# A decoder block on eight cores: chunk 0's projections in other banks, and quotients by VectorE's reciprocal in place of ScalarE's Ln and Exp with a Newton step

**Trace summary.** One profiled execution on the slowest core, in us unless ns is written; L12 is line 12 of the kernel. 1 busy time (PEld: TensorE's weight loads), 2 busy tenths in 40 slices (PEclk: granted clock), 3 DMA queues, 4 the chain that ended last, 5 costly groups with the idle time before them and its releaser, 6 DMA issues.

```text
span 220.5 us, 2798 instructions; the slowest of 8 cores (203.3 to 220.5 us)
## 1 busy us (share of the span) xinstructions
PE 213.8 (97%) x934; PEld 179.8 (82%) x934; DVE 170.6 (77%) x278; ACT 134.0 (61%) x242; POOL 80.1 (36%) x87
## 2 busy tenths in 40 slices
PE   8799999999999999999999999999999999999994
PEld 6588888788888888888888888888988879879884
DVE  0588899987989896968969498395927589496975
ACT  2337999678786574756967465106997443439440
POOL 1013999331235244270813031031742226514500
PEclk9988888888888888888888888888888899999999
DMA  7999956489889989559697508950559473000103
GB/s 168 281 345 331 330 208 109 101 153 208 196 188 238 225 194 189 109 119 217 140 128 131 129 0 117 285 218 12 178 76 207 98 116 79 0 3 0 48 0 143
DMA packets 8365, 33.16 MB, mean 150 GB/s; under 512 B 928, under 2 KB 1312, under 8 KB 7072
## 3 DMA queue, kind: packets, MB, share of 16 engines
q0 software_dynamic: 2880, 12.85, 33.6%
q1 hardware_dynamic: 5472, 20.15, 29.1%
HBM read 31.95 MB, written 1.05 MB: 150 GB/s over the span
## 4 chain that ended last, share of the span: by engine, by line
PE 76%; DVE 11%; ACT 7%; DMA 3%; issue 1%; POOL 0%; POOLq 0%; ACTq 0%
PE bank L376 22%; PE bank L378 21%; PE bank L377 21%; DMA cw_raw<-in_ctx_wk 3%; PE bank L402 2%; PE bank L412 2%; PE bank L407 2%; PE bank L443 1%; PE bank L450 1%; PE bank L441 1%; DVE grec L1259 1%; PE bank L544 1%; DVE grec L1252 1%; DVE fmix_k L1222 1%; PE bank L430 1%
## 5 line engine op out<-in xcount | busy, mean ns | idle before, releaser
L1393 POOL TENSOR_TENSOR y_lo<-yy,y_hi 128x512 fp32r<-128x512 f32 x7 | 9.0, 1286 | 49.3 <-ACT y_hi L685 49.3
L708 ACT ACTIVATE ring_lo<-ring_raw 128x512 fp32r<-128x512 f32 (+1 forms) x27 | 17.6, 651 | 0.0
L1416 POOL TENSOR_TENSOR rstd<-mv,eps 128x1 f32<-128x1 f32 (+1 forms) x10 | 2.8, 282 | 37.0 <-DVE mv L1016 36.0
L1429 POOL TENSOR_TENSOR x_sb<-x_sb,bias_row 128x512 f32<-128x512 f32 x8 | 14.1, 1773 | 1.1 <-DVE xn L1021 1.1
L376 PE MATMUL bank<-mix_v_hi,ring_hi 128*128 128x512 f32 x32 | 13.9, 436 | 0.4 <-issue 0.4
L378 PE MATMUL bank<-ring_hi,y_lo 128*128 128x512 f32 x32 | 13.9, 433 | 0.0
L378 PE MATMUL bank<-mix_k_hi,ring_lo 128*128 128x512 f32 x32 | 13.9, 433 | 0.0
L377 PE MATMUL bank<-mix_r_lo,ring_hi 128*128 128x512 f32 x32 | 13.9, 433 | 0.0
L376 PE MATMUL bank<-mix_r_hi,ring_hi 128*128 128x512 f32 x32 | 13.8, 433 | 0.0
L377 PE MATMUL bank<-mix_k_lo,ring_hi 128*128 128x512 f32 x32 | 13.8, 433 | 0.0
L378 PE MATMUL bank<-mix_v_hi,ring_lo 128*128 128x512 f32 x32 | 13.8, 433 | 0.0
(11 more groups left out here) (216 smaller groups left out, 705.3 us busy)
## 6 DMA issues: line engine op xcount, KB each, us to landing
ring_raw<-in_w_kvr SPq DMA_DIRECT2D x8, 768.0 KB, 9.9
ring_lo<-in_w_kvr POOLq DMA_DIRECT2D x7, 768.0 KB, 8.3
cw_raw<-in_ctx_wk SPq DMA_DIRECT2D x4, 512.0 KB, 8.1
ring_raw<-in_wo_t SPq DMA_DIRECT2D x8, 256.0 KB, 4.1
ring_lo<-in_wo_t POOLq DMA_DIRECT2D x8, 256.0 KB, 6.9
x_sb<-in_x SPq DMA_DIRECT2D x2, 512.0 KB, 11.4
wqx_raw<-in_xwq SPq DMA_DIRECT2D x2, 512.0 KB, 13.2
wvx_raw<-in_xwv_t SPq DMA_DIRECT2D x1, 1024.0 KB, 10.9
```

The costliest lines, as they stand in the source:

```text
L708: sc.activation(dst, src, ACT.Copy, scale=-1.0).then_inc(done, 1)
L1393: gp.tensor_tensor(dst, src, rounded(hi), ALU.subtract).then_inc(done, 1)
L1429: gp.tensor_tensor(x_sb[:, s, :], x_sb[:, s, :], bias_row[:, :], ALU.add).then_inc(x_biased, 1)
```

**Old kernel.**

| | us |
|---|---|
| time, median of 3 (lowest to highest) | 224.37 (222.25 to 224.83) |
| the profiled execution's own time | 222.44 |
| its span, slowest core (core 7) | 220.5 |
| spans of cores 0 to 3, granted clock 0.99 to 1.00 | 203.3 to 205.8 |
| spans of cores 4 to 7, granted clock 0.86 | 219.3 to 220.5 |
| busy on core 7: TensorE | 213.8 (97%) |
| VectorE | 170.6 (77%) |
| ScalarE | 134.0 (61%) |
| GpSimd | 80.1 (36%) |

**Task.**

```python
# layer 1, on layernorm(x); R, K, V mix each token with a neighbour first
e  = exp(clip(-w * t_rem + K, -20, 10));  eu = exp(clip(U + K, -20, 10))
A  = shift(cumsum(e * V)) + eu * V
B  = shift(cumsum(e)) + eu
x += (sigmoid(R) * (A / B)) @ Wo.T + bo
# layer 2: attention over ctx, with a matrix added to the scores
x += softmax((Q @ K.T + score_matrix) / sqrt(32)) @ V @ Wo.T + bo
# layer 3, on layernorm(x) mixed with the token before
x += sigmoid(xr @ W_r.T) * (square(relu(xk @ W_k.T)) @ W_v.T)
```

**Modification.** The quotient of a chunk is now a reciprocal on VectorE and one product; ScalarE's Ln and Exp and VectorE's Newton step are gone, from the chunks and from the gate. The quotient of the chunk before moves ahead of the clip of ee. The query bias product and chunk 0's three projections go to banks 4 to 7, which held the turned tokens, and the later projections to banks 0 to 3 in a new order. With this, some remainders on VectorE and weight splits on ScalarE move by a few places, and the last tile is cut in two halves where it was cut at 384. Below is the core of the diff.

```diff
--- before.py
+++ after.py
@@ -40,11 +40,10 @@
 MIX = {"k": EPS + 0.3 / 11.0, "v": EPS, "r": EPS / 2.0}
 CLIP_LO, CLIP_HI = math.exp(-20.0), math.exp(10.0)
 SIG_CAP = 2.0 ** 60
-LN_SHIFT = 21
 SCALE = 1.0 / math.sqrt(32.0)
 TABLES = "natural_log_exp_and_others"
 WARM_UP = 14
-LAST_PARTS = (slice(0, 384), slice(384, C))
+LAST_PARTS = (slice(0, C // 2), slice(C // 2, C))
 SLOT = KC * C * 4
 TABLE_COLS = P + T + 5 * HC + 5 * KC
 
...
@@ -227,7 +226,7 @@
 
 
         PARTS = (
-            (("o", 0), ("o", 1), ("kvr", 3, 0), ("kvr", 3, 1), ("kvr", 3, 2)),
+            (("kvr", 2, 2), ("o", 0), ("o", 1), ("kvr", 3, 0), ("kvr", 3, 1), ("kvr", 3, 2)),
             (("kvr", 4, 0), ("kvr", 4, 1), ("kvr", 4, 2), ("o", 2)),
             (("kvr", 5, 0), ("kvr", 5, 1), ("kvr", 5, 2)),
             (("kvr", 6, 0), ("kvr", 6, 1), ("kvr", 6, 2), ("o", 3)),
@@ -238,10 +237,37 @@
         RESTS_P, RESTS_V = (0, 1, 2, 3, 8), (4, 5, 6, 7, 9, 10, 11)
 
         def ring_bank(n):
-            return bank[n % 4]
-
-        def attn_group(m, c):
-            return BQ_GROUP + 1 + 3 * c + "kvr".index(m)
+
+            return bank[n % 4] if n < FIRST_ATTN else bank[(n + 2) % 4]
+
+        def attn_bank(m, c):
+
+            if c == 0:
+                return acc[1 + "kvr".index(m)]
+            if m == "r":
+                return bank[2]
+            return bank[(0, 1, 3)[(2 * (c - 1) + "kv".index(m)) % 3]]
+
+        def attn_left(pe, m, c):
+
+            if c == 0:
+                pe.wait_ge(mix_done, 3 * KC)
+            elif m == "r":
+                if c == 1:
+                    pe.wait_ge(g_rest, 3)
+                else:
+                    pe.wait_ge(r_exp, c)
+            elif m == "v":
+                if c == 1:
+                    pe.wait_ge(g_rest, 2)
+                else:
+                    pe.wait_ge(arg_done, c)
+            elif c == 1:
+                pe.wait_ge(g_rest, 1)
+            elif c == 2:
+                pe.wait_ge(g_rest, 4)
+            else:
+                pe.wait_ge(ev_done, c - 1)
 
         def bank_left(pe, n):
 
@@ -249,16 +275,15 @@
                 pe.wait_ge(key_rest, n + 1)
             elif n < 2 * KC:
                 pe.wait_ge(g_rest, n - KC + 1)
-            elif n == BQ_GROUP:
-                pe.wait_ge(fs_biased, BT)
             elif n < FIRST_VAL:
-                c, m = divmod(n - BQ_GROUP - 1, 3)
-                if m == 0:
-                    pe.wait_ge(arg_done, c + 1)
-                elif m == 1:
-                    pe.wait_ge(ev_done, c + 1)
+                if n == FIRST_VAL - 4:
+                    pe.wait_ge(ev_done, HC - 1)
+                elif n == FIRST_VAL - 3:
+                    pe.wait_ge(arg_done, HC)
+                elif n == FIRST_VAL - 2:
+                    pe.wait_ge(ev_done, HC)
                 else:
-                    pe.wait_ge(r_exp, c + 1)
+                    pe.wait_ge(r_exp, HC)
             elif n < FIRST_SCORE:
                 pe.wait_ge(val_rest, n - FIRST_VAL + 1)
             elif n < FIRST_VO:
@@ -465,27 +490,26 @@
 
                 pe.wait_ge(bq_rest, 1)
                 pe.wait_ge(key_rest, KC)
-                bank_left(pe, BQ_GROUP - 4)
+                pe.wait_ge(mix_done, 3 * KC)
                 for k in range(KC):
-                    last = three(ring_bank(BQ_GROUP)[:, :], (bq_hi[:, k, :], bq_lo[:, k, :]),
+                    last = three(acc[0][:, :], (bq_hi[:, k, :], bq_lo[:, k, :]),
                                  whole(key_hi, key_lo, k), k == 0, k == KC - 1)
                 last.then_inc(bq_proj, 1)
 
             def project(m, c):
-                n = attn_group(m, c)
                 j = "kvr".index(m)
                 if c == 0:
                     pe.wait_ge(first_rest, j + 1)
                 else:
                     pe.wait_ge(kvr_rest[c % RING], kvr_uses(c))
-                bank_left(pe, n - 4)
+                attn_left(pe, m, c)
                 for k in range(KC):
                     if c == 0:
                         done = j * KC + k + 1
                         pe.wait_ge(mixrest_p, sum(n < done for n in RESTS_P))
                         if sum(n < done for n in RESTS_V):
                             pe.wait_ge(mixrest_v, sum(n < done for n in RESTS_V))
-                    last = three(ring_bank(n)[:, :], (ring_hi[c % RING][:, j, k * P:(k + 1) * P],
+                    last = three(attn_bank(m, c)[:, :], (ring_hi[c % RING][:, j, k * P:(k + 1) * P],
                                                       ring_lo[c % RING][:, j, k * P:(k + 1) * P]),
                                  whole(mix_hi[m], mix_lo[m], k), k == 0, k == KC - 1)
                 last.then_inc(proj[m], 1)
@@ -496,8 +520,10 @@
                 r = o_place(c)
                 pe.wait_ge(o_rest[r], o_uses(c))
                 if c == 0:
-                    pe.wait_ge(xt_left, KC)
-                    pe.wait_ge(mix_done, 3 * KC)
+                    pe.wait_ge(fs_biased, BT)
+                    pe.wait_ge(arg_done, 1)
+                    pe.wait_ge(ev_done, 1)
+                    pe.wait_ge(r_exp, 1)
                 for s in range(SUB):
                     if c == HC - 1:
                         pe.wait_ge(y_rest_last, s // HALF + 1)
...
@@ -771,38 +797,18 @@
                 act.wait_ge(proj["r"], c + 1)
                 if c > 0:
                     act.wait_ge(d_done, 2 * c)
-                sc.activation(er[:, :, :], seqs(ring_bank(attn_group("r", c))), ACT.Exp, bias=nbr[:, c:c + 1],
+                sc.activation(er[:, :, :], seqs(attn_bank("r", c)), ACT.Exp, bias=nbr[:, c:c + 1],
                               scale=-MIX["r"]).then_inc(r_exp, 1)
-
-            def reciprocal(c):
-
-                act.wait_ge(d_done, 2 * c + 2)
-                act.wait_ge(consts_set, 5)
-                if c > 0:
-                    act.wait_ge(y_done, 3 * c)
-                sc.activation(rc[:, :, :], ss[c % 2][:, :, 0:T], ACT.Ln, scale=2.0 ** -LN_SHIFT).then_inc(rc_done, 1)
-                act.wait_ge(rc_done, 2 * c + 1)
-                sc.activation(rc[:, :, :], rc[:, :, :], ACT.Exp, scale=-1.0, bias=shift[:, 0:1]).then_inc(rc_done, 1)
-
-            def last_reciprocal(b):
-
-                c, rcb = HC - 1, rc[:, b, :]
-                act.wait_ge(d_done, 2 * c + 2 + b)
-                if b == 0:
-                    act.wait_ge(y_done, 3 * c)
-                sc.activation(rcb, ss[c % 2][:, b, 0:T], ACT.Ln, scale=2.0 ** -LN_SHIFT).then_inc(rc_done, 1)
-                act.wait_ge(rc_done, 2 * c + 2 * b + 1)
-                sc.activation(rcb, rcb, ACT.Exp, scale=-1.0, bias=shift[:, 0:1]).then_inc(rc_done, 1)
 
             def last_y_split(b):
                 c = HC - 1
-                act.wait_ge(y_done, 3 * c + 3 * b + 3)
+                act.wait_ge(y_done, c + b + 1)
                 if b == 0:
                     act.wait_ge(wo_done, c - 1)
                 high(y_hi[c % 2][:, b * T:(b + 1) * T], yy[:, b, :], y_high)
 
             def y_split(c):
-                act.wait_ge(y_done, 3 * c + 3)
+                act.wait_ge(y_done, c + 1)
                 if c >= 2:
                     act.wait_ge(wo_done, c - 1)
                 high(y_hi[c % 2][:, :], flat(yy), y_high)
@@ -866,13 +872,9 @@
                     act.wait_ge(squared, 2 * b + j + 1)
                     high(act_hi[:, b, 2 * j:2 * j + 2, :], act_sq[:, b, 2 * j:2 * j + 2, :], act_high)
 
-            def gate_reciprocal(s):
+            def gate_exponent(s):
                 act.wait_ge(capped, s + 1)
                 sc.activation(gate[:, s, :], gate[:, s, :], ACT.Exp, scale=-1.0).then_inc(gate_exp, 1)
-                act.wait_ge(gate_exp, 3 * s + 1)
-                sc.activation(grec[:, s, :], gate[:, s, :], ACT.Ln, bias=1.0).then_inc(gate_exp, 1)
-                act.wait_ge(gate_exp, 3 * s + 2)
-                sc.activation(grec[:, s, :], grec[:, s, :], ACT.Exp, scale=-1.0).then_inc(gate_exp, 1)
 
             def query_bias_high():
 
@@ -927,8 +929,6 @@
             g_split(2)
             kvr_split(2, 0)
             g_split(3)
-            kvr_split(2, 1)
-            kvr_split(2, 2)
 
             def part(what, c, j=None):
                 if what == "kvr":
@@ -940,9 +940,9 @@
 
             for c in range(HC):
                 exp_u(c)
+                if c == 0:
+                    kvr_split(2, 1)
                 exp_e(c)
-                if c > 0:
-                    reciprocal(c - 1)
                 part(*PARTS[c][0])
                 if c > 0:
                     y_split(c - 1)
@@ -950,8 +950,6 @@
                 exp_r(c)
                 for p in PARTS[c][2:]:
                     part(*p)
-            last_reciprocal(0)
-            last_reciprocal(1)
             val_split(0)
             last_y_split(0)
             last_y_split(1)
@@ -969,8 +967,9 @@
             ffn_weight_high("r", (0,))
             vo_split(0)
             probs_split(0)
-            ffn_weight_high("r", (1, 2, 3))
+            ffn_weight_high("r", (1,))
```

(118 more changed lines are left out.)

**Estimate beforehand.** TensorE bounds the chunks before the change, VectorE after it. For core 7, 220.5 + 6 + 1.5 + 3 - 2 = 229 us, with about 2 us standing over the span; predicted 230.5 us, range 221 to 238.

**Effect.** The kernel now needs 4.2% more time.

The changed kernel takes 233.79 us (median of 10, 233.6 to 234.81), the kernel before 223.8 us (median of 10, 221.46 to 225.09): a ratio of 1.0421, with a 95% interval of 1.0383 to 1.0459. It is slower by about 10 us.

What follows compares the result with a forecast made beforehand.

Steps and rivals of the forecast that it cites:

- VectorE becomes the bound of the chunks: Chunks: VectorE overtakes TensorE by 2.2 us a chunk on core 0 and 0.8 on core 7; slower by over 2%: 0.55.
- The size of the reciprocal: Chunks, VectorE: a 128x512 reciprocal takes about 4 us, estimated from a two-element one; up to 4.6 us at 9 ns an element.
- a chunk on VectorE at 13.1 us: Chunks: 10.9 us less 0.45 of wait and 1.37 of two products, plus 4 for the reciprocal.
- +6 us for seven chunks: Chunks on core 7: VectorE exceeds TensorE by 0.8 us a chunk, adding 6 us; on core 0, 15 us.
- +1.5 us for the last: Last chunk: its two half reciprocals add about 1.5 us.
- The tail: After the last cap: two reciprocals and residuals need some 13 us, TensorE covers some 10; +3 on a slow-clock core, more on core 0.
- The gain at the start: Before the first projection: the free bank for the query bias and chunk 0 gives back the 2.2 us gap; 2 us in the sum.
- The other way out: Chunks: reciprocal streams at 0.68 us, VectorE 9.8 us a chunk, TensorE stays bound, 222 us; within 2%: 0.35.

**Why the prediction was right, and where its terms were off.**

**The cause.** The prediction said that the reciprocal on VectorE decides, that it costs several times what an ordinary instruction of that size costs, and that VectorE becomes the bound of the chunks. This is what happened. A reciprocal of 128x512 takes 3.35 us, where the two products it replaces take 0.68 us each. Eleven such and two halves are 40 us of VectorE's time, and VectorE's busy time rose from 170.6 to 198.2 us. With all of them replaced by a clamp of 0.42 us at the same places, the kernel took 203.6 to 206.4 us where the kernel before took 209.0. With the quotients and the gate made again of Ln, Exp and a Newton step and the moved banks kept it took 206.9 us. So the duration of this one instruction is the cause of the slowdown; the rest of the change, taken together, is a gain of 2.1 us.

**The size of the reciprocal was too high.** It was estimated at about 4 us from a reciprocal of two elements, 164 ns, over a base of 146 ns. The two sizes in the changed kernel, 1746 ns for 256 elements and 3348 ns for 512, give 6.3 ns an element over a base of 0.14 us. Nine nanoseconds an element, from a difference of 18 ns, was not enough to read a slope from; it gave the order of size, and that was enough for the sign. The Trainium skill, "VectorE: DVE Perf Modes", section "First, the fixed hardware budget", says that the reciprocal is an iterative divide with a repeat count of 8, not a Newton iteration. Taken as eight cycles an element at the 0.96 GHz of the same page's specifications, 512 elements would be 4.3 us, as an estimate; the trace shows 3.35 us, so the page's count is not the cost of an element, and the measurement decides.

**The chunks.** The prediction put a chunk on VectorE at 13.1 us, against 12.3 us for TensorE at the slower clock and 10.9 us at full clock. Measured: 12.67 us. With 3.35 us in its sum it would have been 12.4 us; the rest goes with VectorE's product ss<-ss,eu, which took 0.69 us before and 1.53 us in seven chunks of the changed kernel, beside GpSimd's remainder of y, while the product sv<-sv,euv fell from 1.11 us on average to 0.69. On a slow-clock core it forecast +6 us for seven chunks and +1.5 us for the last, and added both in full to the span. On core 7, the slowest one, the quotients came later by about that much: the last half quotient by 5.9 us on the clock of the trace, from a first projection that is 2.3 us earlier, so +8.2 us, of which the stretch from the last full quotient to the final half makes 3.8 us, as the quotient of chunk 6 now stands earlier in chunk 7 and more of the chunk lies behind it. But TensorE did not lose all of this. In the chunks of that core it lost nothing; the kernel before had it 4.7 us behind the last quotient, so a part was hidden, and it waited 4.52 us. What brought its loss back to 6.8 us is a step that the prediction did not have: twelve matmuls 0.43 us apart instead of 0.26, 2.1 us more, at a granted clock of 0.51. That 6.8 us come so near to the forecast 7.5 is in part luck. By the Trainium skill, "TensorE: Matmul & The Clock Gate", section "What's actually happening", the array's clock has two states, 1.2 and 2.4 GHz, and idleness leads to the lower; the trace agrees, with the fall behind the 4.52 us idle stretch. The 0.81 that core 7 was granted in the chunks is neither of the two.

**The tail was sized at half.** The prediction allowed +3 us at the end on a slow-clock core, since it counted only the two reciprocals behind the last cap (the clip of a gate tile before its exponent) against the 10 us that TensorE still works. The traces show +6.3 us behind the second of the four caps. All four gate reciprocals count: each with its sum takes 3.77 us in place of two instructions of 0.69 us, 2.4 us more, 9.6 us for four, against which stand only the 3.6 us of waits for ScalarE that VectorE had there, of which 0.6 us remain. With the chunks' quotients put back and the gate's reciprocals left, the kernel took 213.9 us against 206.9 without either: 7 us.

**The gain at the start came out by luck on the slow-clock core.** The prediction gave 2 us there for a gap of 2.2 us before the first projection, which would close as the projection no longer waits for its bank. That gap stood in the trace only on the cores at full clock; core 7, for which the sum was made, had none: its matmuls ran on 0.26 us apart. Its first projection starts 2.3 us earlier all the same, but mostly because it was granted 1.00 instead of 0.81 from 12 to 30 us in that execution; whether the change has a part in that is open. At the next two projections it gains another 0.7 us, where a wait of 0.4 us in front of the second projection is gone; that is all that the banks can be seen to give there. At full clock the gap did close, and the kernel with only this part of the change is faster by 2.1 us, a ratio of 0.9897 (0.9868 to 0.9926): on one core whose traces are level before that point, 3.6 us are won at the start, 2.2 us lost again at two waits in the chunks and at their end, and 1.5 us won in the second layer, where TensorE no longer waits for the remainder of the tile vo.

**The total.** 229 us were forecast for a slow-clock core's span; 231.2 were measured. The terms were -2, +7.5 and +3 us; on core 7 they came out as -3.0 (most of it the clock), +6.8 and +6.3, and +0.6 between them. The forecast time was 230.5 us, the measured one 233.8. Some executions of the experiments had cores at 0.85 to 0.88, and the spans of these say the same: 217 and 219 us without any new reciprocal, 225 to 226 with the gate's alone, 223.5 to 228.5 with the chunks' alone, and about 231 with both. There the gate's cost 7 to 8 us, and the chunks' 5 to 6 on top. The other way out, a reciprocal that streams like a product, is excluded by its 3.35 us; the run with the clamp in the reciprocal's place shows that such a kernel would indeed be faster than before, by 2.2% (0.9 to 3.4) near full clock.

**What the same change costs depends on TensorE's clock.** With TensorE near full clock the chunks' reciprocals cost 16 us (223.1 us against 206.9), as a chunk then takes TensorE only 10.9 us and VectorE still some 12.6. At a granted 0.81 TensorE needs 12.3 us and hides more than half of it: 6.8 us were lost on core 7. So the changed kernel's spans are 226 us on cores near full clock and 231 us on cores at 0.85, where the kernel before has 205 and 220. Why the granted clock differs from one execution to the next stays open.

**What to carry to other kernels.**

A full-size reciprocal on VectorE costs 3.35 us for 128x512 here, five times a product, so on an engine that has only 0.45 us free in a period of 11 it must not replace ScalarE work that nobody waits for, even if it saves two instructions. Count a new instruction against the free time of its own engine in each stretch, and count every copy of it back to the last real wait, not only those behind the last event. Look also at which clock the bound engine had: a VectorE that is 0.4 us a chunk over TensorE at 0.81 is 1.8 us over it at full clock.

**What was not expected of the hardware.**

GpSimd's remainder of y (128x512) took 1287 ns in the kernel before and 1930 ns in the changed one, the same in all seven instances on core 7, where it now runs beside other VectorE instructions than before. A VectorE product that starts while it runs, ss<-ss,eu, took 1.53 us there in seven chunks of eight, where it took 0.69 us before. No engine waited for the remainder on core 7; on a core near full clock TensorE waited 1.8 us for it once. The cause was not looked for.
